# Denominators in four column groups, gathers issued in pairs, logits in two column halves, and separate buffers for the second half

## The diff under test

The denominators of two key tiles and two heads go to four groups of 32 partitions in their bank, so there are four `den` steps per half instead of eight; `sel` then adds the two groups of each head with a matrix `den_pick`. `gather_b` and `gather_a` are issued two pieces at a time, from the two row halves of the table, into two banks. `logits` and `dlogits` put even and odd terms into the two column halves, and `top2` adds these. The down stages of the second half write into `pT` and `x_bd` instead of the first half's buffers. The order in `PROGRAM` is another one, of which only the start is shown.

```diff
 PROGRAM = []
-norm1.0.0 norm1.0.1 xnT.0.0 keep.0.2 norm1.1.0 qkv.0.0 setup.0.0 norm1.1.1 qkv.0.1 squares.0.0 qkv.0.2 qkv.0.3 squares.0.1 xnT.0.1 rms.0.0 parts.0.0
+norm1.0.0 norm1.0.1 norm1.1.0 setup.0.0 norm1.1.1 xnT.0.0 keep.0.2 qkv.0.0 qkv.0.1 squares.0.0 qkv.0.2 qkv.0.3 squares.0.1 xnT.0.1 rms.0.0 parts.0.0
...
+    if _step in ("gather_b", "gather_a"):
+        _fills = [] if _i % 2 else [(_step, _r, _i), (_step, _r, _i + 1)]
...
-        ones = sb("ones", [P, DH])
+        ones, den_pick = sb("ones", [P, D1]), sb("den_pick", [P, HEADS])
...
+        dn_b, dn_a, t2 = [[a.rearrange("q (g k b) -> q g k b", g=G, k=2) for a in both] for both in (
+            (late[1][:, :], pT[:, 0:2, :, :].rearrange("p s h q -> p (s h q)")),
+            (late[2][:, :], pT[:, 2:4, :, :].rearrange("p s h q -> p (s h q)")),
+            (late[3][:, :], x_bd[:, :, :].rearrange("q g a -> q (g a)")))]
...
-                if r == 1:
-                    eng.wait_ge(S["ring_filled"], CLOSED["dstage1", 0, CHUNKS - 1])
...
-            if r == 1:
-                eng.wait_ge(S["dstage2_filled"], CHUNKS)
...
+                setup(V.tensor_tensor(den_pick[:, :], ident[:, 0:DH:D1], ident[:, DH:P:D1], ALU.add))
...
-                emptied(V.tensor_copy(lg[:, :], filled(stage_name, r, 0)[0:HT, 0:E]))
+                bank = filled(stage_name, r, 0)
+                chain.then(V.tensor_copy(lg_odd[:, :], bank[half(1), 0:E]))
+                emptied(V.tensor_tensor(lg[:, :], bank[half(0), 0:E], lg_odd[:, :], ALU.add))
...
                     if r == 1:
-                        dve.wait_ge(S["dstage2_filled"], CHUNKS)
+                        dve.wait_ge(S["ring_filled"], CLOSED["stage1", 1, CHUNKS - 1])
...
+                elif step == "den":
...
+                    n = T * r + 2 * i
+                    pe.wait_ge(S["probs_ready"], n + 2)
+                    for odd in range(2):
+                        for h in range(HEADS):
+                            to = D1 * (HEADS * odd + h)
+                            last = M(bank_at(DEN_BANK)[to:to + D1, :], ones[:, :], pT[:, (n + odd) % SLOTS, h, :], start=i == 0, stop=i == TH - 1)
+                    last.then_inc(S["den_filled"], 1)
...
-                        last = M(bank[:, HEADS * t:HEADS * t + HEADS], den[:, P * t:P * t + P], ident[:, 0:P:DH], start=True, stop=True)
+                        last = M(bank[:, HEADS * t:HEADS * t + HEADS], den[:, P * t:P * t + P], den_pick[:, :], start=True, stop=True)
...
-                        last = M(bank[0:HT, 0:E], xt[:, t4, HT * t2h:HT * t2h + HT], wup[:, t, :], start=(t == 0), stop=(t == T - 1))
+                        last = M(bank[half(t % 2), 0:E], xt[:, t4, HT * t2h:HT * t2h + HT], wup[:, t, :], start=(t < 2), stop=(t >= T - 2))
...
-                    close(M(begin(step, r, i), hot_up[r][rows, :, :, :].rearrange("e s k g -> e (s k g)"), up_tab[table][rows, at:at + BANK],
-                            start=True, stop=True))
+                    free(step, r, i)
+                    for up in range(2):
+                        close(M(ring_bank(step, r, i + up), hot_up[r][half(up), :, :, :].rearrange("e s k g -> e (s k g)"), up_tab[table][half(up), at:at + BANK],
+                                start=True, stop=True))
...
-                        last = M(bank[0:HT, 0:E], h_cols[r][:, o, :], wdn[:, o, :], start=(o == 0), stop=(o == D1 - 1))
+                        last = M(bank[half(o % 2), 0:E], h_cols[r][:, o, :], wdn[:, o, :], start=(o < 2), stop=(o >= D1 - 2))
```

More of the change, by code:

```diff
@@ L72 @@
 for _word in """
-norm1.0.0 norm1.0.1 xnT.0.0 keep.0.2 norm1.1.0 qkv.0.0 setup.0.0 norm1.1.1 qkv.0.1 squares.0.0 qkv.0.2 qkv.0.3 squares.0.1 xnT.0.1 rms.0.0 parts.0.0
-qkv.0.4 qkv.0.5 qkv.0.6 kT.0.0 qT.0.0 qkv.0.7 squares.0.2 squares.0.3 scores.0.0 scores.0.1 rms.0.1 parts.0.1 den.0.0 tables.0.0 values.0.0 scores.0.2
-values.0.1 kT.0.1 qT.0.1 scores.0.3 den.0.1 scores.0.4 tables.0.1 values.0.2 scores.0.5 den.0.2 values.0.3 den.0.3 center.0.0 den.0.4 scores.0.6
-tables.0.2 den.0.5 tables.0.3 values.0.4 tables.0.4 scores.0.7 den.0.6 tables.0.5 scores.1.0 den.0.7 values.0.5 values.0.6 dcopy.0.0 values.0.7
@@ L77 @@
[L77 to L88, removed]
@@ L89 @@
-dgather_a.1.3 end.0.1 dstage1.1.1 end.0.2 dstage1.1.2 dstage2.1.0 end.0.3 dstage2.1.1 dstage1.1.3 dstage2.1.2 dstage2.1.3 end.0.4 end.1.0 end.1.1
-end.1.2 end.1.3 end.1.4
+norm1.0.0 norm1.0.1 norm1.1.0 setup.0.0 norm1.1.1 xnT.0.0 keep.0.2 qkv.0.0 qkv.0.1 squares.0.0 qkv.0.2 qkv.0.3 squares.0.1 xnT.0.1 rms.0.0 parts.0.0
+qkv.0.4 qkv.0.5 squares.0.2 qkv.0.6 kT.0.0 qT.0.0 qkv.0.7 tables.0.0 squares.0.3 scores.0.0 scores.0.1 rms.0.1 scores.0.2 parts.0.1 values.0.0
+tables.0.1 values.0.1 values.0.2 scores.0.3 kT.0.1 den.0.0 den.0.1 scores.0.4 scores.0.5 tables.0.2 values.0.3 scores.0.6 scores.0.7 qT.0.1 values.0.4
@@ new lines @@
+values.0.5 den.0.2 den.0.3 dcopy.0.0 center.0.0 scores.1.0 scores.1.1 tables.0.3 sel.0.0 tables.0.4 values.0.6 values.0.7 ocopy.0.0 back.0.0
+tables.0.5 values.1.0 oT.0.0 wo.0.0 scores.1.2 scores.1.3 norm_y.0.0 norm_y.0.1 values.1.1 norm_y.0.2 den.1.0 norm_y.0.3 den.1.1 norm2.0.0 scores.1.4
+scores.1.5 values.1.2 scores.1.6 norm2.0.1 norm2.0.2 norm2.0.3 values.1.3 scores.1.7 tables.0.6 xt.0.0 x_bd.0.0 den.1.2 den.1.3 logits.0.0 dcopy.1.0
+values.1.4 top2.0.0 prob.0.0 values.1.5 sel.1.0 route.0.0 x_bd.0.1 values.1.6 gather_b.0.0 values.1.7 gather_b.0.1 back.1.0 ocopy.1.0 oT.1.0
@@ new lines @@
+gather_b.0.2 wo.1.0 gather_b.0.3 norm_y.1.0 slotp.0.0 stage1.0.0 stage1.0.1 gather_a.0.0 norm_y.1.1 gather_a.0.1 norm_y.1.2 norm_y.1.3 turn_a.0.0
+stage1.0.2 gather_a.0.2 turn_a.0.1 gather_a.0.3 turn_a.0.2 turn_a.0.3 norm2.1.0 stage1.0.3 norm2.1.1 stage2.0.0 stage2.0.1 gelu.0.0 stage2.0.2
+norm2.1.2 cols.0.0 norm2.1.3 gelu.0.1 gelu.0.2 xt.1.0 logits.1.0 cols.0.1 stage2.0.3 cols.0.2 top2.1.0 gelu.0.3 prob.1.0 route.1.0 x_bd.1.0 cols.0.3
+x_bd.1.1 slotp.1.0 gather_b.1.0 gather_a.1.0 gather_b.1.1 gather_b.1.2 dlogits.0.0 dlogits.0.1 gather_a.1.1 dlogits.0.2 gather_b.1.3 turn_a.1.0
@@ new lines @@
+gather_a.1.2 dlogits.0.3 stage1.1.0 top2.0.1 prob.0.1 stage1.1.1 stage1.1.2 route.0.1 gather_a.1.3 turn_a.1.1 turn_a.1.2 spread.0.0 turn_a.1.3
+dgather_a.0.0 dgather_a.0.1 dgather_b.0.0 dgather_b.0.1 dgather_b.0.2 dgather_b.0.3 stage2.1.0 gelu.1.0 cols.1.0 stage2.1.1 stage1.1.3 stage2.1.2
+gelu.1.1 cols.1.1 stage2.1.3 gelu.1.2 dstage1.0.0 gelu.1.3 cols.1.2 dstage1.0.1 dstage1.0.2 cols.1.3 dstage1.0.3 dgather_a.0.2 dgather_a.0.3
+dlogits.1.0 dlogits.1.1 dlogits.1.2 dlogits.1.3 top2.1.1 dstage2.0.0 dstage2.0.1 dstage2.0.2 prob.1.1 route.1.1 dstage2.0.3 end.0.0 spread.1.0 end.0.1
@@ L91 @@
+dgather_b.1.0 end.0.2 dgather_a.1.0 dgather_b.1.1 end.0.3 dgather_a.1.1 dgather_b.1.2 dgather_a.1.2 dgather_b.1.3 dgather_a.1.3 dstage1.1.0
+dstage1.1.1 dstage1.1.2 dstage1.1.3 dstage2.1.0 dstage2.1.1 end.0.4 dstage2.1.2 dstage2.1.3 end.1.0 end.1.1 end.1.2 end.1.3 end.1.4
 """.split():
@@ L129 @@
     _seen[_step] = NTH[_step, _r, _i] = _seen.get(_step, 0) + 1
[L130 to L147, removed]
+    _fills = [(_step, _r, _i)]
+    if _step in ("gather_b", "gather_a"):
+        _fills = [] if _i % 2 else [(_step, _r, _i), (_step, _r, _i + 1)]
+    _taken = []
+    for _key in _fills:
+        _banks = []
+        if _step == "scores":
+            _banks = [[0, 1], [2, 3]][_i % 2]
+        elif _step == "dstage2":
+            _banks = [] if _i else min([[0, 1], [2, 3], [4, 5]], key=lambda pair: max(_released[b] for b in pair))
+        elif emptiers(*_key):
+            if _step != "dlogits" or _i == 0:
+                _free = [4, 5] if _first < _at < _last else [0, 1, 2, 3, 4, 5]
+                if _at > PROGRAM.index(("dcopy", 1, 0)):
+                    _free.append(DEN_BANK)
+                _banks = [min([b for b in _free if b not in _taken], key=lambda b: _released[b])]
+            if _step != "dlogits" or _i == DLOGITS - 1:
+                CLOSED[_step, _r, 0 if _step == "dlogits" else _key[2]] = len(CLOSED) + 1
+        if _banks:
+            BANKS[_key] = _banks
+            BEFORE.setdefault((_step, _r, _i), []).extend(_user[b] for b in _banks if b in _user)
+            for _b in _banks:
+                _user[_b], _released[_b] = _key, max(_at, _place[EMPTIED_AT.get(_step, lambda r, i: (_step, r, i))(_r, _key[2])])
+            _taken += _banks
@@ L148 @@
+    if (_step, _r, _i) in BEFORE:
+        BEFORE[_step, _r, _i] = list(dict.fromkeys(BEFORE[_step, _r, _i]))
     _fill = fill_emptied_by(_step, _r, _i)
@@ L215, in build_program @@
         h_cols = [a.rearrange("q (o n) -> q o n", o=D1) for a in (late[3][:, :], early[0][:, 0:2 * N])]
-        dn_b = late[1][:, :].rearrange("q (g k b) -> q g k b", g=G, k=2)
-        dn_a = late[2][:, :].rearrange("q (g k a) -> q g k a", g=G, k=2)
-        t2 = late[3][:, :].rearrange("q (g k b) -> q g k b", g=G, k=2)
+        dn_b, dn_a, t2 = [[a.rearrange("q (g k b) -> q g k b", g=G, k=2) for a in both] for both in (
```

(48 more changed lines are left out.)

## What the kernel has to compute

```python
x = x + _layernorm(attention(_layernorm(x)))      # 2 heads of 64; q and k are RMS-normalised
x = x + _layernorm(ffn(_layernorm(x)))            # x seen as (128 tokens, 1024) per core

def kmoe(x_flat, W_router, A, B, scale, bias, d_in1, d_in2, d_out1, d_out2, top_k):
    logits = x_flat @ W_router.T                  # 64 experts, top 2 of them per token
    vals, idx = jax.lax.top_k(logits, top_k)
    probs = jax.nn.softmax(vals, axis=-1)
    xs = x_flat.reshape(-1, d_in1, d_in2)
    Y = jnp.einsum('nkoi,nij,nkpj->nkop', A[idx], xs, B[idx])
    return jnp.einsum('nkop,nk->nop', Y, probs).reshape(-1, d_out1 * d_out2) * scale + bias
h = kmoe(x, up: 32x32 -> 64x64); h = gelu(h); y = kmoe(h, down: 64x64 -> 32x32)
```

## The kernel as it stood

| | us |
|---|---|
| median of 3 timed runs | 167.25 (167.13 to 167.31) |
| the profiled execution, its own time | 166.56 |
| its span (first to last instruction, slowest core) | 164.8 |
| TensorE matmuls busy | 135.1 (82% of the span) |
| TensorE weight loads busy | 80.1 (49%) |
| VectorE busy | 103.7 (63%) |
| ScalarE busy | 82.0 (50%) |

### One profiled run, no edit

The page is one execution under the profiler, slowest core; times in us unless marked ns, Lnnn a source line. Parts: engine busy times, 40 slices in busy tenths (PEclk is TensorE's granted clock), DMA queues, the critical chain, the costliest instruction groups (busy, mean ns, idle before and its releaser), DMA issues.

```text
span 164.8 us, 4894 instructions; the slowest of 8 cores (162.8 to 164.8 us)
## 1 busy us (share of the span) xinstructions
PE 135.1 (82%) x2108; PEld 80.1 (49%) x2108; DVE 103.7 (63%) x332; ACT 82.0 (50%) x128; POOL 9.8 (6%) x13
## 2 busy tenths in 40 slices
PE   0049678999999999969999989899799999689600
PEld 0025332332245223532565666456777999678600
DVE  0487679899216890565686757998816725156481
ACT  3043686762524455992135469986738801452110
POOL 4000000019500000000000000000000000000300
PEclk9999999999999999995999999999999999999985
DMA  5899994000000000000000000000000000000202
GB/s 95 202 276 213 220 230 203 4 0 0 0 0 4 0 0 2 0 0 4 2 0 4 0 4 0 0 4 0 4 4 4 6 0 8 4 4 4 51 16 66
DMA packets 2853, 6.75 MB, mean 41 GB/s; under 512 B 784, under 2 KB 1424, under 8 KB 2448
## 3 DMA queue, kind: packets, MB, share of 16 engines
q1 hardware_dynamic: 2256, 6.05, 15.1%
q10 hardware_dynamic: 576, 0.40, 1.4%
HBM read 5.92 MB, written 0.52 MB: 39 GB/s over the span
## 4 chain that ended last, share of the span: by engine, by line
PE 72%; DVE 9%; ACT 8%; issue 4%; DMA 3%; SPq 0%; DVEq 0%; ACTq 0%
PE psum L847 17%; PE psum L909 7%; PE psum L834 7%; PE psum L992 5%; PE psum L942 5%; PE psum L976 5%; PE psum L933 5%; PE psum L921 4%; DMA xin<-in_x 3%; PE psum L815 3%; PE psum L956 2%; PE psum L966 1%; ACT x_bd L362 1%; PE psum L854 1%; PE psum L925 1%
## 5 line engine op out<-in xcount | busy, mean ns | idle before, releaser
L404 ACT ACTIVATE pT<-psum,shift,exp_scale 128x1024 f32<-128x1024 f32 x16 | 19.2, 1205 | 20.4 <-PE psum L834 20.4
L847 PE MATMUL psum<-pT,early 128*64 128x512 f32 x64 | 17.7, 653 | 0.0
L847 PE MATMUL psum<-pT,ones 128*64 128x512 f32 x64 | 16.8, 610 | 0.7 <-ACT pT L404 0.7
L909 PE MATMUL psum<-up_tab,hot_up 64*128 64x512 f32 x32 | 14.5, 642 | 0.0
L992 PE MATMUL psum<-late 64*32 64x32 f32 x512 | 9.2, 193 | 1.6 <-issue 1.6
L362 ACT ACTIVATE x_bd<-xt 32x256 f32<-32x256 f32 x16 | 10.3, 642 | 0.2
L699 DVE STREAM_TRANSPOSE early<-psum 128x512 f32<-128x512 f32 x8 | 8.2, 1054 | 3.4 <-PE psum L909 3.3
L808 PE MATMUL psum<-cst,xn 128*128 128x128 f32 x8 | 1.7, 350 | 10.4 <-ACT xn L376 10.4
L992 PEld LDWEIGHTS psum<-late 64*32 64x32 f32 x512 | 8.7, 110 | 2.7 <-issue 2.5
L454 ACT ACTIVATE rows_a<-psum,slot_prob 128x512 f32<-128x512 f32 x8 | 5.5, 688 | 8.3 <-PE psum L909 7.4
L921 PEld LDWEIGHTS psum<-early,x_bd 64*64 64x64 f32 x256 | 8.0, 135 | 3.2 <-issue 2.3
(11 more groups left out here) (153 smaller groups left out, 235.1 us busy)
## 6 DMA issues: line engine op xcount, KB each, us to landing
late<-in_a_down SPq DMA_DIRECT2D x2, 512.0 KB, 11.8
late<-in_b_down SPq DMA_DIRECT2D x2, 512.0 KB, 15.5
wdn<-in_w_down SPq DMA_DIRECT2D x1, 1024.0 KB, 18.0
xin<-in_x SPq DMA_DIRECT2D x4, 128.0 KB, 5.1
up_tab<-in_a_up SPq DMA_DIRECT2D x1, 512.0 KB, 6.4
up_tab<-in_b_up SPq DMA_DIRECT2D x1, 512.0 KB, 9.4
out<-ydn SPq DMA_DIRECT2D x4, 128.0 KB, 2.4
cst<-in_shape_consts SPq DMA_DIRECT2D x1, 272.0 KB, 16.0
```

Source lines behind the costliest of these rows:

```text
L404: A.activation(pT[:, n % SLOTS, :, :].rearrange("p h q -> p (h q)"), bank_pair(step, r, i), ACT.Exp, bias=shift[:, 0:1], scale=exp_scale[: ...
L847: last = M(bank[half(h), :], vv[:, i, DH * h:DH * h + DH] if step == "values" else ones[:, :], pT[:, n % SLOTS, h, :], start=first, stop=f ...
L909: close(M(begin(step, r, i), hot_up[r][rows, :, :, :].rearrange("e s k g -> e (s k g)"), up_tab[table][rows, at:at + BANK], start=True, st ...
```

## Measured

Faster: a run takes 6.7% less time than it did.

The changed kernel takes 155.81 us (median of 4 runs, 155.53 to 156.81) against 167.23 us before (median of 4); the ratio is 0.9328, with a 95% interval of 0.9287 to 0.937. The forecast was 157 us.

The account below looks back on a forecast made before the run. TensorE was taken to bound the kernel, busy 135.1 of 164.8 us and 72% of the last chain. Denominators 6, gathers 2 to 3, logits 2 and buffers under 1 made about 10 us less: 157 us, range 152 to 163.

Parts of the forecast that it names:

- Denominators: Row sums with `ones`: with four groups of 32, two steps cost what one did; 7 us less, 6 us counted.
- inside a stretch where TensorE never rests: Claim that all 7 us saved on the row sums with `ones` lie where TensorE is never idle.
- Gathers: Gathers issued in pairs: eight pairs of 1.15 us, 9.2 us against 14.5 us busy; 5 us less, 2 to 3 counted.
- the discount: Gathers' 5 us counted as 2 to 3: VectorE busy 13.46 of 15 us from 105 to 120 us, transposes not shortened.
- Logits: `dlogits` and `logits` halved: 4 us and 1 us less, added VectorE copies in `top2` give back about 0.5; 2 us counted.
- The discount for other engines: `dlogits` and `logits` savings of 4 and 1 us counted as only 2, since TensorE alone does not decide everywhere.
- Own buffers: Separate buffers for the second half take away two waits near the end, under 2 us together; under 1 us counted.
- The sum of 10 us: Counted gains together: 6 us denominators, 2 to 3 gathers, 2 logits, under 1 buffers, from some 18 us of TensorE time.
- The way to slower: Four column groups don't overlap, probabilities are held longer, clock is lower for longer: about 169 us; chance of slower 0.08.
- The 3.43 us that it quoted as four steps: Example of a lower granted clock near 75 us, where four steps were said to take 3.43 us.

## Review

### Why the prediction came out near, and where its steps missed

**What made the gain.** The change took 11.4 us (167.23 to 155.81, ratio 0.9328, 0.9287 to 0.937). The cause is TensorE time taken off the chain, by matmuls that share the array, in an order that lets the time be used. Undone singly in the changed kernel, the packed denominators are worth 4.9 us, the halved logits 3.2, the paired gathers 2.5, and the second half's own buffers 0.2, which is no measurable difference. With all four undone, the new order that is left takes 164.92 us, 3.0 less than the kernel before on the same chip (ratio 0.9822); in that order the four together are therefore worth 8.3 us (0.9822 against 0.9328). Put into the old order, they take 163.05 us, ratio 0.9716, and bring 4.8 us. About 1.7 us of the gain come by way of the clock: before the change it fell on seven of eight cores between attention and the end of the second half's up projection, where the core on which it stayed full was 1.7 us quicker than the median; after the change it stays full there on all eight.

**Denominators, forecast 6 us on the chain.** The step was that four column groups of 32 run side by side as two of 64 did, so that two key tiles cost what one did. That is what the trace shows: 16 instructions take 1.92 us with four groups and 3.60 us with two, a factor of 1.9. The Trainium skill says in "TensorE: Matmul & The Clock Gate" (Part 3: Packing small matmuls — row/col tiling) that matmuls that each use only a few columns of the array, placed at different groups of 32 output partitions, run concurrently. The trace agrees, by that same 1.92 against 3.60 us. The size was off by one clause: that all of it lies "inside a stretch where TensorE never rests". Two of the eight steps stand behind the last `scores`; with the packing undone, attention (first to last `scores`) grew by 4.6 us in the median core and the stretch behind it by nothing. So it was 4.9 us, not 6.

**Gathers, forecast 2 to 3 us of 5.** A pair was expected at 1.15 us and takes 1.06 to 1.13; busy time fell from 14.5 to 8.7 us. With the gathers single again the kernel took 158.28 us, so the pairing is worth 2.5 us, inside the forecast. The reason given for the discount was that VectorE's transposes behind the gathers are not shortened. That holds in part only, and the match is partly luck: of 4.2 us more of gathers, the stretch that holds them grew by 2.6 to 3.4 us on the cores at full clock, and the time came out lower because the down stages of the end took 2.0 us less, for a reason that was not tried. The transposes themselves did keep their time, 1054 ns before and 1056 after, and behind a pair of gathers the chain now runs through two of them, 1.92 us. The Trainium skill warns in "TensorEngine Tiling (Array Packing)" (PSUM Bottleneck) that tiling speeds up TensorE but not the emptying of PSUM; the trace agrees, by these 1.92 us behind 1.11 us of gathers.

**Logits, forecast 2 us.** This term was too small: with whole logits the kernel took 159.00 us, 3.2 more. Both `dlogits` went from 8.5 to 4.4 us of busy time and both `logits` from 2.2 to 1.4, as forecast; the four added VectorE copies of 0.23 us are 0.9 us and not 0.5. The discount for other engines was too large for the second half's `dlogits`: they lie on the chain nearly whole, and the tail (from the last `stage2` of the second half to the last `dstage2`) is 1.5 us shorter with them halved. In the median core the span changed by 1.7 us only; why the slowest core loses more was not taken apart.

**Own buffers, forecast under 1 us.** This held: with shared buffers the kernel took 156.02 us. The reason is not one that was forecast. The new order puts the second half's down gathers behind the first half's last `dstage2`, so the shared buffers are free when they are wanted, and what is waited for is ScalarE, which empties seven gathers in a row in 3.55 us.

**The order, not in the sum.** This is the step that failed. The sum priced each part where it stood in the trace before and took no account of the new order of the steps. It counts twice. It is worth 3.0 us by itself, for which the denominators' two-tile steps (14.5 us busy, still in two column groups, against 16.8 with single steps) and the clock that stays full are part of the reason. And with the parts in, it is worth 6.5 us (ratio 0.9716 in the old order, 0.9328 in the new). In the old order, with all four parts, attention is 2.7 us longer, and the stretch from there to the end of the second half's up projection 3.9 us, of which about 1.5 is a lower clock: on one core two `values` steps take 3.52 us in place of 1.87. The sum of 10 us met 11.4 only because the order is part of the change, which is luck: in the old order, from whose rows it was worked out, the parts bring 4.8. Nor was it forecast that the tail gives 2.8 us back. It grows with the new order even when all four parts are undone (28.9 against 27.1 us), and it is 27.8 us when the parts stand in the old order.

**The way to slower.** It needed four groups that don't overlap, and a lower clock for longer. The groups overlap. (The 3.43 us that it quoted as four steps are eight instructions, which are two `values` steps; at full clock they take 1.87.) The mean granted clock fell from 0.974 to 0.966 in the median core of the first die, but the low stretch in the middle of the span vanished; the new one lies in the tail, where on four of the eight cores the second half's `dstage1` takes 5.43 to 5.50 us, against 3.95 to 3.97 on the other four. Little of these 1.5 us reaches the end: the spans of the four slowed cores are 152.9 to 153.6 us, those of the others 152.1 to 153.0.

### What to carry to other kernels

Where a matmul fills half of the array, look in the trace for work of its kind that already shares the array: what that costs is the price of the packed form, and here it foretold all three packings (1.87, 1.15 and 2.01 us; they took 1.85, 1.06 to 1.13 and 2.09). Then ask which engine sets the pace right behind each place, piece by piece, since a quarter of the denominators lay where TensorE did not. And where a change comes with a new order, price the order as a part of its own: here the same four parts were worth 4.8 us in the order laid for the old durations and 8.3 us in the new one.

### What the runs showed of the hardware that was not expected

With 64 columns of moving data, a matmul of 128 x 64 weights in alternating column halves costs 2.09 us for 64 instructions, against 3.88 us in one half, though each needs its own weight load of 0.14 us. That is the pace of alternating quarters of the array (2.01 us for 64): with all 128 rows in use, two column halves alternate as well as two quarters on the diagonal. The forecast had taken this pace from the quarters; that it holds with all rows in use is what the run adds.

Whether the clock fell was not the same on every core of one execution, though all run the same steps. Before the change TensorE was busy for 6.60 us (core 0) and 6.61 us (core 5) of the 8 us from 66 to 74 us; between 74 and 79 us the granted clock was then 0.66 on the one and 1.00 on the other, and the same two `values` steps took 3.43 and 1.87 us.
